# A decoder tower on one core: the loop of the engines over layers 1 to 4 written out layer by layer

## The chip, the cores and the metric

The kernel runs on one core of a Trainium2 chip. A core has five engines, each with its own instruction stream: TensorE (PE, matmuls; its weight loads are listed as PEld), VectorE (DVE), ScalarE (ACT), GpSimd (POOL) and SyncE (SP, which here only issues transfers). Engines wait for each other through semaphores. The metric is the device time of one execution in microseconds (us), as the median of several runs.

## The reference

Eight sequences of 256 tokens go through an embedding with a mask, one global causal attention, and six local layers (`DEPTH = 6`, numbered 0 to 5 here). Everything is in float32, width 256, 16 heads of 64.

```python
h = take(weight * (mask_u < 0.9) / 0.9, ids)              # 8 x 256 x 256
h = h + global_attention(layernorm(h))                    # causal, rotary, 16 heads
x = layernorm(h)
for i in range(6):                                        # local layers
    q, k, v = split(shift_tokens(x) @ Wqkv[i])            # 256 -> 3 x 1024
    q, k = l2norm(q) * q_scale[i], l2norm(k) * k_scale[i] # then rotary with scales
    x = local_attention(q, k, v) @ Wo[i] + x              # each token sees itself and 64 back
    xn = layernorm(shift_tokens(x)) * g[i] + b[i]
    a, gate = split(xn @ W1[i] + b1[i])                   # 256 -> 2 x 682
    x = (a * gelu(gate)) @ W2[i] + b2[i] + x              # 682 -> 256
return h + x
```

## The kernel before

The state of all eight sequences stays on the chip (`xT`), and the work goes in steps. A step handles four sequences at once, each in another phase: the projection to q, k, v of sequence s (`b.q`), the attention of sequence s - 1 (`b.a`), layer norm and first MLP product of s - 2 (`b.f`), second MLP product of s - 3 (`b.d`). Across the border of two layers the phases overlap in the same way. So there are eight steps for the global attention, eight for each of the six local layers, numbered 0 to 7 in the layer, and three at the end that drain the phases. To keep float32 accuracy, most products are done as three matmuls on high and low halves (`Wh`, `Wl`, `xsh`, `xsl`).

Every engine runs the same list of steps, through `bodies(eng, body)`, and what an engine does in a step is written out by hand in its own `local_step`. Nothing else sets the order: an engine's instructions stand in the program as its `local_step` calls them, and waits on semaphores keep the engines together. The values that a step waits for are counts, such as `NCH * b.n_q + c + 1`, that grow with the number of the step.

In the list, `eng.Fori` is a loop at run time: a branch on the engine and a register that holds the loop's index. Where an index is such a register, each value that a wait needs, and each address that depends on it, is worked out by register instructions ahead of the instruction that uses it. Where it is a number of Python's, they are constants of the program. In the kernel before:

- steps 0, 1, 2 and 7 of layer 0, and steps 0, 1 and 2 of layer 5, are written out with constants;
- steps 3 to 6 of layer 0 (line 323), and 3 to 7 of layer 5 (line 311), are loops over the sequence with a constant layer;
- layers 1 to 4 are one outer loop (line 326) over the layer, which holds steps 0, 1, 2 written out, an inner loop over steps 3 to 6 (line 311), and step 7 written out; all of them have the layer in a register.

Steps 0, 1 and 7 also convert the next weights (`cut_qkv`, `cut_wo`, `cut_w1`) and so have somewhat more work than steps 3 to 6. SP loads the weights from a loop of its own over the layers (line 427).

Lines that come up below, by engine. TensorE: transposes of q and k (497), projection (477 to 479), marker matmul ahead of the local scores (527), transposes of the probabilities (549), values (569), output projection (592 to 595), second MLP product (651). DVE: copy of kT (1207), masked scores and their maxima (1217), gated product (1334), addition of the attention (1356), addition of the MLP (1373).

Of the kernel before, what the change touches and what calls it, by code (L numbers as in the profile page):

```python
# [27 lines left out]
DEPTH, WINDOW = 6, 64  # L28
# [77 lines left out]
def tower_kernel(nc, ids, emb_w, emb_u, wq, wk, wv, bqkv, wo, bo, l_wqkv, l_qk_scale, l_wo, l_par,  # L106
# [7 lines left out]
    with ctx:  # L114
# [167 lines left out]
        def bodies(eng, body):  # L282

            def g(q, a, f):
                body(Body(Stage("G", q, 0), None if a is None else Stage("G", a, 0),
                          None if f is None else Stage("G", f, 0), None,
                          q, 0 if a is None else a, 0, 0, 0 if f is None else f))

            def l(layer, s, before="L"):
                n = SEQS * layer + s  # L290
                prev = "L" if before == "L" else "G"
                if isinstance(s, int) and s == 0:
                    a, f = Stage(prev, SEQS - 1, layer - 1), Stage(prev, SEQS - 2, layer - 1)
                elif isinstance(s, int) and s == 1:
                    a, f = Stage("L", 0, layer), Stage(prev, SEQS - 1, layer - 1)
                else:
                    a, f = Stage("L", s - 1, layer), Stage("L", s - 2, layer)
                n_f = 0 if f.kind == "G" else n - 2
                if f.kind == "G" or (isinstance(n, int) and n == 2):
                    d, n_d = None, 0  # L300
                elif isinstance(s, int) and s < 3:
                    d, n_d = Stage("L", SEQS - 3 + s, layer - 1), n - 3
                else:
                    d, n_d = Stage("L", s - 3, layer), n - 3
                body(Body(Stage("L", s, layer), a, f, d, SEQS + n, SEQS + n - 1, n_f, n_d, SEQS + n - 2))

            def rest(layer, end):
                l(layer, 0)
                l(layer, 1)
                l(layer, 2)  # L310
                with eng.Fori(3, end) as s:
                    l(layer, s)

            g(0, None, None)
            g(1, 0, None)
            g(2, 1, 0)
            with eng.Fori(3, SEQS - 1) as s:
                g(s, s - 1, s - 2)
            g(SEQS - 1, SEQS - 2, SEQS - 3)
            l(0, 0, "G")  # L320
            l(0, 1, "G")
            l(0, 2)
            with eng.Fori(3, SEQS - 1) as s:
                l(0, s)
            l(0, SEQS - 1)
            with eng.Fori(1, DEPTH - 1) as layer:
                rest(layer, SEQS - 1)
                l(layer, SEQS - 1)
            rest(DEPTH - 1, SEQS)
            n = SEQS * DEPTH  # L330

            def last(seq):
                return Stage("L", seq, DEPTH - 1)
            body(Body(None, last(SEQS - 1), last(SEQS - 2), last(SEQS - 3),
                      SEQS + n, SEQS + n - 1, n - 2, n - 3, SEQS + n - 2))
            body(Body(None, None, last(SEQS - 1), last(SEQS - 2), SEQS + n, SEQS + n, n - 1, n - 2, SEQS + n - 1))
            body(Body(None, None, None, last(SEQS - 1), SEQS + n, SEQS + n, n, n - 1, SEQS + n))
# [112 lines left out]
        def _(pe):  # L450
# [361 lines left out]
            pe.wait_ge(a_e, SEQS)  # L812
            pe.wait_ge(a_n, SEQS)
            bodies(pe, body)
            def restore(i, e):

# [12 lines left out]
        def _(act):  # L829
# [289 lines left out]
            act.wait_ge(qz_zeroed, 1)  # L1119
            keep_norm(SEQS - 1)  # L1120
            bodies(act, body)
            def restore(i, e):
                act.wait_ge(pe_y, 2 * i + e + 1)
# [6 lines left out]
        def _(dve):  # L1130
# [418 lines left out]
            dve.wait_ge(a_e, SEQS)  # L1549
            dve.wait_ge(a_n, SEQS)  # L1550
            bodies(dve, body)
            dve.wait_ge(v_out, SEQS * DEPTH)
            dve.wait_ge(s_hb, 16)
# [167 lines left out]
```

## Time and profile before

| | us |
|---|---|
| median of 3 runs (3334.76 to 3335.28) | 3335.09 |
| the profiled execution's own time | 3334.14 |
| its span, first to last instruction | 3332.3 |
| TensorE busy | 3150.5 (95%) |
| DVE busy | 2701.5 (81%) |
| ACT busy | 2306.7 (69%) |
| POOL busy | 1808.6 (54%) |

The span lies inside the profiled execution's time; what is around it is the start and the end of the program. Busy shares are means over the whole span; matmuls overlap, so a busy TensorE is not TensorE at its best. A wait is named by the instruction that waited and the one that released it; "issue" stands where the engine was idle and the profile shows nothing that it waited for. The granted clock of TensorE is given as a share of its full 2.4 GHz.

### The profile page before, as it was taken

The numbers are of one execution on the slowest core, as the hardware profiler recorded it, in microseconds if no ns is written. First come the engines' busy times: TensorE is split into PE (matmuls) and PEld (weight loads), VectorE is DVE, ScalarE is ACT, GpSimd is POOL, SyncE is SP. The second block draws the span as 40 slices with busy tenths as digits, with TensorE's granted clock in tenths as the row PEclk, the third lists the DMA queues.
The fourth block names the chain that finished last, engine by engine and source line by source line (L and its number), as shares of the span: only waits on it lengthen the run. The fifth ranks groups of instructions, "written<-read, shape, count | busy, mean of one in ns | idle before, by whom it ended". The sixth has DMA issues, their size and how long they took to land.

```text
span 3332.3 us, 86878 instructions
## 1 busy us (share of the span) xinstructions
PE 3150.5 (95%) x28720; PEld 2747.1 (82%) x28720; DVE 2701.5 (81%) x7976; ACT 2306.7 (69%) x6773; POOL 1808.6 (54%) x1101
## 2 busy tenths in 40 slices
PE   3899998899999999999999999999999999999997
PEld 2777776788888888888888888888888888888886
DVE  6787888888888888878888888888887888888874
ACT  3566666767677777777676767777776768776764
POOL 5321125755567564667555675646675556755550
PEclk9999999999999999999999999999999999999998
DMA  4000011000010000100000100001000001000001
GB/s 117 5 5 4 6 35 48 2 1 0 0 43 32 10 0 0 33 25 28 1 0 7 38 31 10 0 0 33 25 28 1 0 7 37 32 9 0 0 0 51
DMA packets 45098, 58.79 MB, mean 18 GB/s; under 512 B 15632, under 2 KB 32012, under 8 KB 44696
## 3 DMA queue, kind: packets, MB, share of 16 engines
q1 hardware_dynamic: 43288, 51.11, 5.0%
q0 software_dynamic: 1536, 4.20, 0.5%
q8 instruction: 151, 2.47, 0.3%
q14 instruction: 123, 1.01, 0.1%
HBM read 51.10 MB, written 4.19 MB: 17 GB/s over the span
## 4 chain that ended last, share of the span: by engine, by line
PE 70%; DVE 13%; issue 8%; ACT 7%; DMA 0%; POOL 0%; DVEq 0%; ACTq 0%; POOLq 0%; SPq 0%
PE A L477 8%; PE A L479 7%; PE A L478 7%; PE A L651 7%; PE T L497 5%; PE S L524 4%; PE O L569 4%; PE T L549 4%; PE S L592 3%; PE S L594 3%; PE S L595 3%; PE S L639 2%; DVE Pr L1256 2%; PE O L574 2%; DVE t L1278 2%
## 5 line engine op out<-in xcount | busy, mean ns | idle before, releaser
L1576 POOL TENSOR_TENSOR qr<-qr,t 128x512 f32<-128x512 f32 x448 | 585.0, 1306 | 1063.3 <-DVE t L1278 1063.3
L917 ACT ACTIVATE Pr<-Pr,nm 128x128 f32<-128x128 f32 x1536 | 594.4, 389 | 228.4 <-DVE nm L1217 228.2
L477 PE MATMUL A<-Wh,xsh 128*128 128x512 f32 x1344 | 570.2, 424 | 10.7 <-DVE xT L1373 9.6
L479 PE MATMUL A<-Wh,xsl 128*128 128x512 f32 x1344 | 532.5, 396 | 0.0
L478 PE MATMUL A<-Wl,xsh 128*128 128x512 f32 x1344 | 532.4, 396 | 0.0
L1585 POOL TENSOR_TENSOR rn<-ssq,minus_half 128x32 f32<-128x32 f32 x96 | 520.8, 5425 | 0.0
L1597 POOL TENSOR_TENSOR qr<-qr,rn 128x512 f32<-128x512 f32 x384 | 446.0, 1191 | 7.5
L1256 DVE TENSOR_TENSOR Pr<-Pr,rr 128x512 f32<-128x512 f32 x448 | 434.1, 1009 | 7.7
L1217 DVE CUSTOM_DVE_ANT_0 Pr<-S,mk 128x128 f32<-128x128 f32 x1792 | 402.2, 284 | 21.0 <-issue 20.7
L1274 DVE TENSOR_TENSOR qr<-raw,tab 128x512 f32<-128x512 f32 x448 | 378.7, 845 | 9.3 <-ACT raw L850 9.3
L1278 DVE TENSOR_TENSOR t<-raw,tab 128x512 f32<-128x512 f32 x448 | 361.5, 807 | 0.0
L927 ACT ACTIVATE PT<-T 128x512 f32<-128x512 f32 x448 | 246.5, 598 | 158.2 <-PE T L549 156.8
L849 ACT ACTIVATE sq<-A 128x512 f32<-128x512 f32 x384 | 226.0, 588 | 150.2 <-PE A L479 143.2
L477 PEld LDWEIGHTS A<-Wh,xsh 128*128 128x128 f32 x1344 | 253.9, 189 | 73.6 <-issue 17.3
L569 PE MATMUL O<-PT,V 128*64 128x128 f32 x1792 | 283.7, 295 | 22.9 <-ACT PT L927 16.3
L479 PEld LDWEIGHTS A<-Wh,xsl 128*128 128x128 f32 x1344 | 253.8, 189 | 60.4
L850 ACT ACTIVATE raw<-A 128x512 f32<-128x512 f32 x448 | 262.8, 588 | 49.0 <-PE A L479 38.0
L478 PEld LDWEIGHTS A<-Wl,xsh 128*128 128x128 f32 x1344 | 254.5, 189 | 42.9
L917 ACT ACTIVATION_READ_ACCUMULATOR Pr<-Pr,nm 128x1 f32 x1536 | 288.5, 188 | 0.0
L1269 DVE TENSOR_REDUCE ssq<-sq 128x8 f32<-128x512 f32 x384 | 260.2, 678 | 24.2 <-ACT raw L850 23.1
L549 PE MATMUL T<-idf,Pr 128*128 128x128 f32 x1792 | 240.7, 275 | 29.5 <-DVE Pr L1256 17.5
L651 PE MATMUL A<-G,W 128*128 128x256 f32 x1152 | 264.3, 379 | 0.7 <-DVE G L1334 0.7
(157 smaller groups left out, 8329.8 us busy)
## 6 DMA issues: line engine op xcount, KB each, us to landing
Wraw<-in_l_wqkv SPq DMA_DIRECT2D x72, 256.0 KB, 3.0
W1raw<-in_l_w SPq DMA_DIRECT2D x6, 1408.0 KB, 6.0
Wo<-in_l_wo SPq DMA_DIRECT2D x6, 1024.0 KB, 5.6
W<-in_l_w SPq DMA_DIRECT2D x6, 640.0 KB
kept<-hT SPq DMA_DIRECT2D x8, 256.0 KB, 2.5
qr<-kept SPq DMA_DIRECT2D x1, 2048.0 KB, 7.8
tab<-in_tab_l SPq DMA_DIRECT2D x6, 256.0 KB, 3.2
Wraw<-in_wq SPq DMA_DIRECT2D x4, 256.0 KB, 6.0
```

Source lines behind the costliest of these rows:

```text
L477: mm(ps[:, :], xsh[:, k, toks], Wh[:, k, kind, cols], start=(k == 0 and b.q.kind == "L"), stop=False)
L478: mm(ps[:, :], xsh[:, k, toks], Wl[:, k, kind, cols], start=False, stop=False)
L479: last = mm(ps[:, :], xsl[:, k, toks], Wh[:, k, kind, cols], start=False, stop=(k == KD - 1))
L569: mm(to[:, 0:P], V[:, 0, cols], p[:, 0, :], start=True, stop=True)
L651: last = mm(A[1][:, o * SEQ:(o + 1) * SEQ], W2[:, m, o * P:(o + 1) * P], G[:, m, :], start=(m == 0), stop=(m == MT - 1))
L917: last = f(x, x, ACT.Exp, bias=nm[:, u % 2, i:i + 1], scale=-1.0, accum_out=rs[:, u % 2, i:i + 1])
L1217: return v.tensor_tensor_reduce(to, of, mask, -1.0, 3e38, ALU.add, ALU.min, least_to)
L1256: v.tensor_tensor(x, x, r[:, :, a, :, None].to_broadcast((P, 2, TT, P)), ALU.mult).then_inc(v_p, 1)
L1278: v.tensor_tensor(t2[:, slot % 2, :].rearrange("p (h x d) -> p h x d", x=2, d=32), r.rearrange("p (h x d) -> p h x d", x=2, d=32)[:, :, :: ...
L1576: p.tensor_tensor(chunk(slot), chunk(slot), t2[:, slot % 2, :], ALU.add).then_inc(g_add, 1)
L1585: p.tensor_tensor(rn[:, half, :], ssq[:, half, :], minus_half[:, 0:1].to_broadcast((P, 4 * 8)), ALU.pow).then_inc(g_rn, 1)
L1597: p.tensor_tensor(x, x, rn[:, half, i * 8:(i + 1) * 8, None].to_broadcast((P, 8, DH)), ALU.mult).then_inc(g_rot, 1)
```

## The change

In `bodies`, the outer loop over layers 1 to 4 becomes a loop of Python: the four layers are written into the program one after the other, on TensorE, ACT, DVE and POOL alike. `rest(layer, SEQS - 1)` keeps its inner `eng.Fori(3, end)` over the sequences, so each layer has an inner loop of its own at a place of its own in the program. SP's loop is not touched.

```diff
@@ -323,7 +323,7 @@
             with eng.Fori(3, SEQS - 1) as s:
                 l(0, s)
             l(0, SEQS - 1)
-            with eng.Fori(1, DEPTH - 1) as layer:
+            for layer in range(1, DEPTH - 1):
                 rest(layer, SEQS - 1)
                 l(layer, SEQS - 1)
             rest(DEPTH - 1, SEQS)
```

On TensorE, the end of step 7 in the kernel before, with the branch back to the start of the outer loop, and behind it the start of layer 5:

```order
L592 MATMUL S<-OTh,Woh 128x256
L594 MATMUL S<-OTl,Woh 128x256
L595 MATMUL S<-OTh,Wol 128x256
L326 REGISTER_ALU
L326 COMPARE_AND_BRANCH
L497 MATMUL T<-idf,qr 128x128 x8
L651 MATMUL A<-G,W 128x256 x6
```

The same place between layers 1 and 2 in the changed kernel:

```order
L592 MATMUL S<-OTh,Woh 128x256
L594 MATMUL S<-OTl,Woh 128x256
L595 MATMUL S<-OTh,Wol 128x256
L497 MATMUL T<-idf,qr 128x128 x8
L651 MATMUL A<-G,W 128x256 x6
L527 MATMUL S<-idb 128x64
```

The branch and its register instruction are gone, and the transposes of step 0 follow the output projection of step 7 directly.

On DVE, the start of step 0 in the outer loop of the kernel before (ISA rows with a line alone are register instructions too; `xT` is the state, `kT` the transposed keys, `S` the scores):

```order
L1356 TENSOR_TENSOR xT<-xT,S 128x2x256
L326 UNCONDITIONAL_BRANCH
L326 ISA
L1206 REGISTER_ALU
L1207 COPY kT<-T 128x512
L1163 REGISTER_ALU
L1169 TENSOR_TENSOR xsl<-xT,xsh 128x256 x2
L1212 ISA
L1213 REGISTER_ALU
L1214 MEMSET gate 128x1
```

The start of step 0 of layer 2 in the changed kernel:

```order
L1289 TENSOR_SCALAR ssq<-ssq 128x32
L1329 TENSOR_TENSOR OTl<-O,OTh 128x512
L1356 TENSOR_TENSOR xT<-xT,S 128x2x256
L1207 COPY kT<-T 128x512
L1169 TENSOR_TENSOR xsl<-xT,xsh 128x256 x2
L1214 MEMSET gate 128x1
```

The work is the same and in the same order; the register instructions between are gone. This is also how steps 0 to 2 of layer 5 and step 7 of layer 0 stand in the kernel before.

## Rows read from the trace of the kernel before

**Rows 1.** The page: an engine's busy time; the chain that ended last, by engine.
```profile
PE 3150.5 (95%) x28720; PEld 2747.1 (82%) x28720; DVE 2701.5 (81%) x7976; ACT 2306.7 (69%) x6773; POOL 1808.6 (54%) x1101
...
PE 70%; DVE 13%; issue 8%; ACT 7%; DMA 0%; POOL 0%; DVEq 0%; ACTq 0%; POOLq 0%; SPq 0%
```

**Rows 2.** Timeline of TensorE, start and length: the mark of layer 0's step 7.
```profile
908.63 0.19 PE L527 MATMUL S<-idb 128*128 128x64 bf16 x1
```

**Rows 3.** Windows (stretch, its length, engines' busy us): step 4 of layers 1, 5.
```profile
core 0: us, PE busy (x) PEld busy (x) DVE busy (x) ACT busy (x) POOL busy (x), PEclk, DMA share, GB/s
...
1195.95:1251.77 55.82, 55.54 (x518) 49.14 (x516) 46.28 (x135) 40.02 (x117) 31.07 (x20) 1.00 0.00 0
...
3021.43:3077.24 55.81, 55.53 (x517) 49.15 (x516) 46.26 (x135) 40.01 (x117) 31.07 (x20) 1.00 0.00 0
```

**Rows 4.** Lines 326, 311: TensorE's branches, ns min/median/max (PEldq: its sequencer).
```profile
L326 PEldq COMPARE_BRANCH  x4: 76/3387/3580, 1415.7 to 2787.3; - x4
...
L311 PEldq COMPARE_BRANCH  x21: 76/208/227, 1189.8 to 3238.5; - x21
```

**Rows 5.** Timeline of TensorE, layers 1 to 2; idle time before it in brackets.
```profile
1419.38 1.09 PE L497 MATMUL T<-idf,qr 128*128 128x128 f32 x8 [1.45 <-issue]
```

**Rows 6.** Timeline of DVE at the same place.
```profile
1421.92 0.69 DVE L1207 COPY kT<-T 128x512 f32<-128x512 f32 x1 [3.26 <-issue]
```

**Rows 7.** Windows: step 7 with the next layer's step 0, layers 0 to 4.
```profile
908.63:1024.80 116.17, 112.90 (x1033) 98.30 (x1032) 97.23 (x275) 85.79 (x240) 76.55 (x43) 1.00 0.12 36
1363.39:1481.39 118.00, 113.39 (x1033) 98.33 (x1032) 98.09 (x275) 85.79 (x240) 76.67 (x43) 1.00 0.12 35
1820.00:1938.68 118.68, 113.63 (x1033) 98.41 (x1032) 98.05 (x275) 85.76 (x240) 76.66 (x43) 1.00 0.12 36
2278.59:2396.38 117.79, 113.21 (x1033) 98.33 (x1032) 97.40 (x275) 85.75 (x240) 76.64 (x43) 1.00 0.12 36
2734.99:2851.02 116.03, 112.45 (x1034) 98.29 (x1032) 97.66 (x275) 85.71 (x240) 77.05 (x43) 1.00 0.12 35
```

**Rows 8.** Windows: step 7 of layer 0, of layer 4; step 0 of layer 5.
```profile
908.63:966.04 57.41, 56.21 (x517) 49.07 (x516) 48.43 (x135) 43.80 (x121) 34.90 (x20) 1.00 0.21 62
...
2734.99:2792.83 57.84, 56.22 (x518) 49.06 (x516) 48.79 (x135) 43.80 (x121) 35.40 (x20) 1.00 0.20 61
2792.83:2851.02 58.19, 56.23 (x518) 49.23 (x516) 48.87 (x140) 41.91 (x119) 41.65 (x24) 1.00 0.03 9
```

**Rows 9.** Windows: steps 1, 2 of layer 1; step 2 of 3; steps 1, 2 of 5.
```profile
1024.80:1082.48 57.68, 55.77 (x517) 49.14 (x516) 46.38 (x132) 44.28 (x121) 38.02 (x24) 1.00 0.10 37
1082.48:1140.14 57.66, 55.69 (x517) 49.22 (x516) 49.29 (x136) 40.02 (x118) 38.55 (x24) 1.00 0.04 14
...
1996.38:2055.33 58.95, 56.98 (x517) 50.20 (x516) 48.89 (x136) 40.01 (x118) 38.82 (x24) 0.97 0.05 14
...
2851.02:2908.23 57.21, 55.75 (x518) 49.12 (x516) 45.98 (x132) 44.40 (x121) 38.28 (x24) 1.00 0.11 37
2908.23:2965.62 57.39, 55.68 (x518) 49.22 (x516) 48.84 (x136) 40.14 (x117) 38.58 (x24) 1.00 0.04 14
```

**Rows 10.** TensorE's waits in steps 4.7, 0.7, 5.0, 1.1, 5.1, 1.2, 5.2 (layer.step).
```profile
PE S L592 <- DVE G L1334: 0.6, 1, 0.6
...
PE S L592 <- DVE G L1334: 0.2, 1, 0.2
...
PE A L477 <- DVE xT L1373: 0.7, 1, 0.7
...
PE T L549 <- DVE kT L1207: 1.6, 1, 1.6
...
PE T L549 <- DVE kT L1207: 1.1, 1, 1.1
...
PE A L477 <- DVE xT L1373: 1.7, 1, 1.7
...
PE A L477 <- DVE xT L1373: 1.4, 1, 1.4
```

## The prediction

> **What bounds the kernel now.** I read the busy shares and the chain that ended last first: TensorE (PE) works 95% of the span, the chain lies 70% on it, 13% on VectorE (DVE), and 8% on "issue", time in which the next instruction had not reached its engine [rows 1]. So a gain must come out of the few per cent in which TensorE stands still, and the change touches only loop control and the registers that feed waits and addresses.
>
> The second view was a ruler. Each local step issues one small matmul of line 527 in front of each unit's scores; the first of the four in a step marks it [rows 2]. I call the stretch from one step's mark to the next one's by the step's number 0 to 7 in its layer; the next step's first transposes and the first half of its second MLP product (line 651) fall into the end of it. Between marks stand the windows.
>
> Steps 3 to 6 are the inner loop and take 55.82 us each in layer 1, where the layer is a register, and 55.81 in layer 5, where it is a constant [rows 3]. A register layer therefore costs nothing in the inner loop, and I count that loop at zero. Its cover is that each of these steps is TensorE's own work (55.5 us busy of 55.8). If the cover went, the two rows would differ already.
>
> That leaves steps 7, 0, 1 and 2 of layers 1 to 4, and the program has their twins already: layer 0's step 7 and layer 5's steps 0 to 2 are written out with constants in the kernel before, and the order lists of the changed kernel have them in layers 1 to 4 instruction for instruction. So the price of every edit can be read as the difference of two stretches of one trace.
>
> **The change part by part.** *Back edges of the outer loop.* Three are taken (layers 1 to 2, 2 to 3, 3 to 4); the fourth falls through. The branch on TensorE's sequencer takes 76 ns falling through and 3.4 to 3.6 us when taken, the inner loop's at most 0.23 us [rows 4]. TensorE then idles 1.45 us before the transposes of line 497, with "issue" as the cause [rows 5], and DVE 3.26 us before line 1207 [rows 6]. Not all of that ends in the time, since the engines' slack overlaps. So I take steps 7 and 0 as a pair: 118.00, 118.68 and 117.79 us with the edge taken, 116.03 without (layers 4 to 5) [rows 7]. 354.47 - 3 x 116.03 = 6.38 us. From below, an edge is worth TensorE's 1.45 us less the 0.7 of a wait behind it that the late start had hidden (DVE's addition of the MLP, line 1373, in layer 5's step 0 [rows 10]): 0.75 each, 2.2 in all. From above, DVE's whole 3.26 each, 9.8 in all. Below nothing is excluded: the fall-through row is there. I take 6.4, since the pair holds all engines.
>
> The Trainium skill (Runtime: NRT & Kernel Launch, section "Instruction fetch mechanics") says that instructions stream in sequentially in blocks, and that a taken branch to a place outside the resident blocks waits for a DMA fetch. The outer edge agrees (3.4 us), the inner one does not wait at all (0.2 us), so on this kernel the rule splits the two loops; by it the sum is the same, and it has one use against the change, which is the third rival below.
>
> *Step 7 with constants.* 57.84 us with a register (layer 4, falling through), 57.41 with constants (layer 0) [rows 8]. The cause is seen: TensorE waits 0.6 us for DVE's gated product (line 1334) in the one and 0.2 in the other [rows 10], DVE having fewer register instructions in its queue. 4 x 0.43 = 1.72. Low end 0 (TensorE could come early and wait the 0.43 again at line 1373), high end 1.72.
>
> *Step 0 with constants.* Layer 1's step 0 is reached without an edge, with a register: its pair with layer 0's step 7 took 116.17 [rows 7]; both with constants would be 57.41 + 58.19 = 115.60 [rows 8]. Gain 0.57, between 0 and 0.57. The other three layers' step 0 is in the first term already, since its comparison has layer 5's.
>
> *Step 1.* 57.68 in layer 1 and within 0.02 of that in the other three (one row stands), against 57.21 in layer 5 [rows 9]: 4 x 0.47 = 1.88. TensorE waits there for DVE's copy of kT (line 1207), 1.6 us against 1.1 [rows 10]. Between 0 and the whole wait, 6.4; I take the twin.
>
> *Step 2.* 57.66 three times (one row stands) and 58.95 in layer 3, against 57.39 [rows 9]: 231.93 - 229.56 = 2.37. Of this, 3 x 0.27 and the same 0.27 in layer 3 are the shorter wait for line 1373 (1.7 to 1.4 us [rows 10]); the other 1.29 is layer 3's granted clock, 0.97 on average where the other steps have 1.00, thus a short stay at 1.2 in place of 2.4 GHz. It fell in the one of four equal steps with the 1.7 us wait, and layer 5's shorter wait had none, so I count it as gone. Between 0 and 1.7 x 4 + 1.29 = 8.1.
>
> *What is added.* Nothing but program text: four copies instead of one. Copies run once each, in a straight line, as layer 0's step 7 into layer 1 and layer 4's into layer 5 do now. The DMAs of weights come from SP's own loop, which stays; no wait is added and no instruction passes another.
>
> Sum: 6.38 + 1.72 + 0.57 + 1.88 + 2.37 = 12.92 us. The profiled execution took 3334.14 us (span 3332.3 and 1.84 around it): 3321.2. The median of the runs shown, 3335.09, is 0.95 above the profiled one, so I forecast a median of 3322.2, 0.39% less, and write 3322.
>
> **Rivals.** *Only the edges count.* The registers' gains are returned at the next wait, since DVE and TensorE pace each other at line 1373; the clock dip stays. For it: the 0.7 us wait at line 1373 in step 0 is the same in layer 1's register step and layer 5's constant step (one row stands [rows 10]). Against it: twins of steps 1 and 2 differ by 0.47 and 0.27 every time. 3335.09 - 6.38 = 3328.7, 0.19% less, which is "no change": 0.2% (6.7 us) is about what a measurement of this kernel can tell from none.
>
> *More than the twins.* Step 7 and step 0 both with constants stand nowhere together; DVE could come early enough to take away the 0.7 us at line 1373 in each of four layers: 2.8 us more, 3319.4. Against it: that wait follows TensorE's own scores by a fixed chain, and no twin shortened it.
>
> *The inner loops lose their place.* Five inner loops (layers 1 to 5) move in memory. If a loop's text no longer lay within the resident blocks, each of its taken edges would cost what the outer one does, 6.38 / 3 = 2.13 us; 3 edges in each of layers 1 to 4, 4 in layer 5. The change turns slower from 7 such edges on (12.92 / 2.13 = 6.1), so from three loops. Three loops of layers 1 to 4: 9 x 2.13 = 19.2, 3341.4. Against it: layer 0's, the layers' and layer 5's loops lie at three different places, none of their edges takes over 0.23 us [rows 4], and their windows moved no DMA at all (0 GB/s [rows 3]).
> The same section of the Trainium skill says "The IRAM is only 2 cache lines", of 256 instructions each; a step of TensorE has 516 weight loads and 517 or 518 matmuls, so by that sentence every inner edge would wait already, and the rows differ from it; by the sizes that the section gives ahead of it (2048 instructions on TensorE) the loops fit, as the rows say.
>
> *It does nothing:* straight code would stall at block borders as much as the edge did. Against it: the two straight passages of today show no such idle row. 3335.
>
> **How the numbers follow.** Forecast 0.79, more than the twins 0.07, edges alone 0.08, loops lose their place 0.03, nothing 0.03. Faster by over 0.2%: 0.79 + 0.07 and a good third of the edges-alone case, 0.89; within 0.2%: the rest of that case and nothing, 0.08; slower: 0.03. The forecast's own range is 3320 to 3325 (one or two short falls of the clock at 1.3 us each above, step 0 below). The low ends of the terms together (edges at 2.2, the rest nothing) would be 3332.9, the high ends (9.8 + 1.7 + 0.6 + 6.4 + 8.1 = 26.6) 3308.5; both need every twin to mislead. For 8 in 10 I reach from 3318 (the second rival) to 3328 (just short of the first).
>
> **What would show it.** In the profile after: windows of steps 7 and 0 together of 115 to 116 us for every layer, steps 1 and 2 at 57.2 and 57.4 in all layers, steps 3 to 6 at 55.8; no idle row "issue" at line 497 or line 1207 where a layer begins; waits at lines 1334, 1207 and 1373 as in the twins. Wrong would be: a step 3 to 6 above 55.9 or a taken inner branch over 1 us (third rival); step 0 of each layer grown by what step 7 lost (first rival); idle "issue" rows of TensorE inside steps 0 to 2 (the last).

## The result, and the profile after

The median went from 3335.09 us (3334.01 to 3336.54, 7 runs) to 3324.21 us (3322.4 to 3325.9, 7 runs): a ratio of 0.9966, 95% interval 0.9956 to 0.9976, so 0.34% faster. The forecast was 3322.2.

The profiled execution of the changed kernel took 3325.90 us (span 3324.1); it is the slowest of the seven. The page of the profile, in the lines that answer to [rows 1] (busy times, a queue that carries instructions, chain by engine):

```profile
PE 3148.2 (95%) x28720; PEld 2747.1 (83%) x28720; DVE 2694.8 (81%) x7976; ACT 2306.0 (69%) x6773; POOL 1808.6 (54%) x1101
...
q8 instruction: 142, 2.33, 0.3%
...
PE 70%; DVE 13%; ACT 9%; issue 7%; DMA 0%; POOL 0%; DVEq 0%; ACTq 0%; POOLq 0%; SPq 0%
```

Busy times are what they were, as the work is the same. The queue of instructions, q8, moved 151 packets before, so the four copies cost no more fetching than the one text did in its four trips. "Issue" on the chain fell from 8 to 7%. The prediction took these 8% for instructions that had not reached their engine; with 7% left where the layers' loop is gone, most of it is something else, which the profile does not name.

Where the time went stands in four windows, before and then after: from the start to layer 0's step 1, layers 1 to 4, layer 5, and the end. (Layer 0's steps 1 to 7, between the first two, take 392.63 us in both.) Columns as in [rows 3]. Of the kernel before:

```profile
0.00:573.41 573.41, 470.32 (x3986) 388.18 (x3987) 446.37 (x1530) 340.00 (x1123) 182.97 (x135) 0.99 0.10 27
966.04:2792.83 1826.79, 1788.89 (x16514) 1574.21 (x16512) 1514.34 (x4312) 1320.52 (x3784) 1110.87 (x657) 1.00 0.05 16
2792.83:3244.68 451.85, 445.31 (x4130) 393.28 (x4128) 373.46 (x1076) 325.90 (x940) 273.66 (x165) 1.00 0.02 8
3244.68:3332.34 87.66, 67.18 (x585) 59.30 (x583) 37.96 (x132) 37.62 (x109) 3.83 (x5) 0.89 0.14 49
```

Of the changed kernel:

```profile
0.00:574.61 574.61, 470.15 (x3987) 388.05 (x3987) 446.96 (x1530) 339.57 (x1123) 183.17 (x135) 0.99 0.10 27
967.24:2782.64 1815.40, 1785.36 (x16513) 1573.79 (x16512) 1507.71 (x4312) 1320.58 (x3784) 1110.34 (x657) 1.00 0.05 16
2782.64:3236.04 453.40, 446.79 (x4129) 394.34 (x4128) 373.13 (x1076) 325.79 (x940) 274.00 (x165) 1.00 0.03 8
3236.04:3324.09 88.05, 67.05 (x585) 58.72 (x583) 37.95 (x132) 37.59 (x109) 3.84 (x5) 0.88 0.14 49
```

Layers 1 to 4 lost 11.39 us. The other three stretches, whose program is the same, took 1.20, 1.55 and 0.39 us more. The 1.55 is read below; the 1.20 lies in the embedding, ahead of anything that was changed.

The steps, in the order of [rows 7 to 9]: four steps of layers 0 and 1, an inner step, and the pairs of steps 7 and 0 of layers 1 to 4 with the step 2 of layers 2 and 5 between them.

```profile
909.84:967.24 57.40, 56.20 (x517) 49.07 (x516) 48.42 (x135) 43.76 (x121) 34.90 (x20) 1.00 0.19 62
967.24:1025.44 58.20, 56.17 (x517) 49.17 (x516) 48.88 (x140) 41.87 (x119) 41.67 (x24) 1.00 0.03 10
1025.44:1082.65 57.21, 55.74 (x517) 49.12 (x516) 45.98 (x132) 44.38 (x121) 38.28 (x24) 1.00 0.10 37
1082.65:1140.05 57.40, 55.69 (x517) 49.22 (x516) 48.82 (x136) 40.11 (x118) 38.59 (x24) 1.00 0.05 14
1195.86:1251.68 55.82, 55.54 (x517) 49.14 (x516) 46.27 (x135) 39.98 (x117) 31.08 (x20) 1.00 0.00 0
1363.31:1478.86 115.55, 112.36 (x1033) 98.22 (x1032) 97.26 (x275) 85.64 (x240) 76.53 (x43) 1.00 0.12 36
1536.10:1595.04 58.94, 57.22 (x517) 50.38 (x516) 48.49 (x136) 40.23 (x118) 38.89 (x24) 0.97 0.04 13
1818.41:1934.02 115.61, 112.39 (x1033) 98.25 (x1032) 97.30 (x275) 85.64 (x240) 76.59 (x43) 1.00 0.11 36
2271.87:2387.42 115.55, 112.40 (x1033) 98.26 (x1032) 96.42 (x275) 85.65 (x240) 76.64 (x43) 1.00 0.11 36
2725.27:2840.82 115.55, 112.37 (x1034) 98.23 (x1032) 97.26 (x275) 85.65 (x240) 76.53 (x43) 1.00 0.12 36
2898.03:2956.99 58.96, 57.24 (x518) 50.34 (x516) 48.60 (x136) 40.22 (x118) 38.89 (x24) 0.97 0.05 13
```

Pairs of 115.55 to 115.61 where 115.60 was worked out, steps 1 and 2 at 57.21 and 57.40 for 57.21 and 57.39, inner steps unmoved but for one (55.93, read below). But step 2 of layers 2 and 5 took 58.94 and 58.96, at a mean granted clock of 0.97: the short stay at 1.2 GHz (a "fall of the clock" below) that the kernel before had once in layers 1 to 5, in layer 3, is here twice, in other layers.

TensorE's waits are those of the twins [rows 10], within 0.1 us. In layer 1 it waits for line 1334 in step 7, for line 1373 in step 0, for line 1207 in step 1 and for line 1373 in step 2:

```profile
PE S L592 <- DVE G L1334: 0.2, 1, 0.2
...
PE A L477 <- DVE xT L1373: 0.7, 1, 0.7
...
PE T L549 <- DVE kT L1207: 1.0, 1, 1.0
...
PE A L477 <- DVE xT L1373: 1.4, 1, 1.4
```

The place of the old back edge between layers 1 and 2, in the timeline of TensorE and then in that of DVE (beside [rows 5, 6]):

```profile
1417.21 1.04 PE L497 MATMUL T<-idf,qr 128*128 128x128 f32 x8
```

```profile
1418.29 0.69 DVE L1207 COPY kT<-T 128x512 f32<-128x512 f32 x1 [0.19 <-PE T L497]
```

Neither engine waits on "issue" there: no idle time is noted for TensorE, and DVE waits 0.19 us for TensorE's transposes. The inner loops' branches on TensorE's sequencer, in their five new places (the answer for line 311, to [rows 4]):

```profile
L311 PEldq COMPARE_BRANCH  x21: 76/207/208, 1189.7 to 3229.9; - x21
```

### The profile page after: what moved, and what is told of

It reads as the page before. It is cut to its first block, busy times and chain, and to the rows that moved or that the text cites. A ratio compares the mean times of both kernels' runs of the same rounds, so it can differ in the third digit from the quotient of the medians.

```text
span 3324.1 us, 84314 instructions
## 1 busy us (share of the span) xinstructions
PE 3148.2 (95%) x28720; PEld 2747.1 (83%) x28720; DVE 2694.8 (81%) x7976; ACT 2306.0 (69%) x6773; POOL 1808.6 (54%) x1101
## 4 chain that ended last, share of the span: by engine, by line
PE 70%; DVE 13%; ACT 9%; issue 7%; DMA 0%; POOL 0%; DVEq 0%; ACTq 0%; POOLq 0%; SPq 0%
PE A L477 9%; PE A L479 7%; PE A L478 7%; PE A L651 6%; PE T L497 4%; PE S L524 4%; PE T L549 4%; PE O L569 4%; PE S L592 3%; PE S L594 3%; PE S L595 3%; ACT Pr L917 2%; DVE Pr L1256 2%; PE S L639 2%; PE O L574 2%
## 5 line engine op out<-in xcount | busy, mean ns | idle before, releaser
L1256 DVE TENSOR_TENSOR Pr<-Pr,rr 128x512 f32<-128x512 f32 x448 | 441.7, 1026 | 7.7
```

Source lines behind the costliest of these rows:

```text
L1256: v.tensor_tensor(x, x, r[:, :, a, :, None].to_broadcast((P, 2, TT, P)), ALU.mult).then_inc(v_p, 1)
```

## Experiments

The theory to test was the prediction's: three back edges and, in steps 7, 0, 1 and 2, register instructions on the engine that TensorE waits for. Eleven runs were made, two of them repeats (e2 of the changed kernel, e10 of e4). Where a median of the kernel before is given, it is that of its runs beside them on the same chip.

**Loops of a single trip (e1).**

```diff
-            for layer in range(1, DEPTH - 1):
-                rest(layer, SEQS - 1)
-                l(layer, SEQS - 1)
+            for first in range(1, DEPTH - 1):
+                with eng.Fori(first, first + 1) as layer:
+                    rest(layer, SEQS - 1)
+                    l(layer, SEQS - 1)
```

> The four layers stand one after the other as in the changed kernel, but each inside a loop of a single trip, so that the layer is still a register and every register instruction of the kernel before remains; only the taken back edges are gone. If the gain is the sum of edges and constants (my theory), this kernel keeps the edges' part alone: about 6.4 us below the kernel before, 3328.7, with step 7 and the next step 0 at 116.0 to 116.2 us in every layer, step 1 at 57.7 and step 2 at 57.66. If the edges were all of it, it would equal the changed kernel, 3324. If the edges were nothing and the registers all, 3335.

Measured: 3324.01 us (before 3336.26), the changed kernel's time, and its steps. It did not test what it was made for, because the layer did not stay a register: TensorE's sequencer executed 1097 register instructions of the kind ALU_OP, the changed kernel's 1093, and the kernel before 1745 (counted in the traces). What the loop leaves is four more of them and a branch at each layer's end that is never taken (76 ns each on TensorE's sequencer), and that cost nothing that shows. Edges and registers had to be told apart otherwise (e5 to e8).

**The changed kernel again (e2), and without inner loops (e3).**

> The changed kernel once more. My theory: the steps repeat to 0.05 us, and what differs between executions is the number of short falls of the granted clock in a step 2 (1.3 to 1.65 us each) and some tenths to a us in the embedding. So times stand near 3322.4, 3324.2 and 3325.9, by none, one or two falls. Rival: the falls belong to certain layers (2 and 5) of this program, then the profile has them there again and the time is 3325.9 whenever it has two.

Measured: 3323.11 us (3322.0 to 3326.09). One fall of the clock, in layer 3's step 2; the others' step 2 at 57.40:

```profile
1535.61:1593.01 57.40, 55.69 (x517) 49.22 (x516) 48.83 (x136) 40.10 (x118) 38.59 (x24) 1.00 0.04 14
1989.15:2048.02 58.87, 57.15 (x517) 50.33 (x516) 48.48 (x136) 40.22 (x118) 38.90 (x24) 0.97 0.04 13
```

So the falls do not belong to a layer of the program; that rival is out. Nor do the times stand neatly at three values, as was expected.

For e3, `with eng.Fori(3, end) as s:` in `rest` became `for s in range(3, end):`.

> The inner loops over the sequences of layers 1 to 5 are written out too, so no loop is left in these layers and all values are constants. My theory: TensorE is the bound of steps 3 to 6 and the inner edge costs at most 0.23 us on its sequencer, hidden behind its queue; so these steps stay at 55.8 us and the time at 3324, within 2 us. Rival: registers and edges cost there too, as in steps 1 and 2 (0.27 to 0.47 us a step): 20 to 21 steps, 5 to 10 us less, 3314 to 3319. Second rival: text that runs once only must be fetched all the way and stalls somewhere: over 3326.

Measured: 3324.16 us. An inner step, here without loop or register:

```profile
1197.36:1253.18 55.82, 55.54 (x518) 49.14 (x516) 45.66 (x135) 40.14 (x117) 31.29 (x20) 1.00 0.01 1
```

DVE has 0.6 us less to do in it, and the step is as long as before: TensorE is its bound. Text that runs once costs next to nothing: TensorE idled 0.2 us on "issue" in step 1 of layers 1 and 4, and the time is the changed kernel's.

**Two trips of two layers (e5).**

```diff
-            for layer in range(1, DEPTH - 1):
-                rest(layer, SEQS - 1)
-                l(layer, SEQS - 1)
+            with eng.Fori(0, 2) as trip:
+                for layer in (2 * trip + 1, 2 * trip + 2):
+                    rest(layer, SEQS - 1)
+                    l(layer, SEQS - 1)
```

> Layers 1 to 4 as an outer loop of two trips with two layers written out in each: every index is a register, as in the kernel before, and one back edge is taken (layers 2 to 3) in place of three. Theory (edges 6.4 us, constants the rest): steps 7 and 0 together take 118 to 118.7 us at that edge and 116.0 to 116.2 at the borders of layers 1 to 2 and 3 to 4; steps 1 and 2 stay at 57.7 and 57.66 us; the time is 4.3 us below the kernel before. Rival (edges are all, the constants come to nothing): steps 1 and 2 at 57.2 and 57.4 here too, and about 3.6 us above the changed kernel.

Measured: 3334.23 us (before 3335.31; ratio 0.9997, 0.9987 to 1.0006), no difference that can be told. The pairs of steps 7 and 0 (layers 1 to 2 without an edge, 2 to 3 with it), step 1 of layer 2, step 2 of layer 1 and of layer 2:

```profile
1364.14:1480.70 116.56, 112.75 (x1034) 98.39 (x1032) 97.56 (x275) 85.72 (x240) 76.95 (x43) 1.00 0.12 36
1819.32:1937.77 118.45, 113.67 (x1034) 98.51 (x1032) 97.82 (x275) 85.73 (x240) 76.67 (x43) 1.00 0.12 36
...
1480.70:1538.40 57.70, 55.77 (x517) 49.20 (x516) 46.46 (x132) 44.25 (x121) 38.06 (x24) 1.00 0.10 36
1081.67:1140.89 59.22, 57.25 (x517) 50.39 (x516) 49.15 (x136) 39.99 (x118) 38.81 (x24) 0.97 0.05 14
1538.40:1596.06 57.66, 55.69 (x517) 49.26 (x516) 49.30 (x136) 40.00 (x118) 38.54 (x24) 1.00 0.04 14
```

Registers without an edge make the pair 116.56, above the 116.0 to 116.2 expected, so steps 7 and 0 owe about 1.0 us of a pair (116.56 - 115.55) to registers. An edge on top costs 118.45 - 116.56 = 1.89 here; in the kernel before 118.00, 118.68 and 117.79 [rows 7], thus 354.47 - 3 x 116.56 = 4.79 for three. The prediction had 6.38. The rival that constants come to nothing is out: steps 1 and 2 are as long as before. That the time hardly moved is so far as the trace tells it: layers 1 to 4 took 1825.70 us in this profile with two falls of the clock, against 1826.79 with one; two edges at 1.60 (4.79 / 3) would be 3.2 us and one fall gives half of it back. The expected 4.3 us had the edge too large and no falls. The profiled execution was the fastest of the ten (3331.80), so for the median this account is not shown.

**One engine alone keeps the loop (e6 TensorE, e7 DVE, e8 ACT).** In the changed kernel (e6; e7 has `nc.vector` and e8 `nc.scalar` in place of `nc.tensor`):

```diff
-            for layer in range(1, DEPTH - 1):
+            def layer_work(layer):
                 rest(layer, SEQS - 1)
                 l(layer, SEQS - 1)
+            if eng is nc.tensor:
+                with eng.Fori(1, DEPTH - 1) as layer:
+                    layer_work(layer)
+            else:
+                for layer in range(1, DEPTH - 1):
+                    layer_work(layer)
```

> The changed kernel, but TensorE alone keeps the outer loop of the kernel before (its branch, its registers); the other engines have the layers written out. Theory: TensorE's own stall at an edge is 1.45 us, of which 0.7 comes back at line 1373, so steps 7 and 0 together take 116.3 to 117.0 us at the three edges (115.6 without); TensorE's register instructions are hidden behind its queue of matmuls, so steps 1 and 2 stay at 57.2 and 57.4. Time 2 to 4 us above the changed kernel. Rival: TensorE's registers are what makes steps 1 and 2 long: 57.7 and 57.66 there.

> The changed kernel, but VectorE alone keeps the outer loop of the kernel before. Theory: VectorE is the engine that TensorE waits for at lines 1207, 1334 and 1373, so its register instructions are what makes steps 1, 2 and 7 long: 57.7, 57.66 and 57.8 us as in the kernel before; its stall of 3.26 us at an edge gives pairs of steps 7 and 0 of 117 to 118 us. Time 8 to 11 us above the changed kernel. Rival: ScalarE's registers are the cause; then steps 1 and 2 stay at 57.2 and 57.4 here.

> The changed kernel, but ScalarE alone keeps the outer loop of the kernel before. Theory: ScalarE is not waited for in steps 1 and 2 but through VectorE, and its stall at an edge (1.5 to 1.8 us) is the shortest and lies beside others' work; steps 1 and 2 stay at 57.2 and 57.4 us, the pairs of steps 7 and 0 at 115.6 to 116, the time within 2 us of the changed kernel. Rival: ScalarE's registers, the most of the three (314 in the outer loop's text against 206 and 197), delay the exponentials on which lines 1256 and 1373 wait: step 2 and step 7 long as in the kernel before, 4 to 6 us more.

Measured: e6 3328.44 us, e7 3336.90, e8 3324.61, all beside 3335.31 for the kernel before (e7's ratio 1.0003, 0.9993 to 1.0012). Of e6, the three pairs with an edge, then steps 1 and 2 of layer 1:

```profile
1362.43:1479.48 117.05, 113.03 (x1034) 98.38 (x1032) 96.85 (x275) 85.66 (x240) 76.20 (x43) 1.00 0.12 36
1817.42:1934.75 117.33, 113.05 (x1033) 98.42 (x1032) 96.87 (x275) 85.65 (x240) 76.00 (x43) 1.00 0.12 36
2274.12:2390.97 116.85, 112.86 (x1033) 98.38 (x1032) 96.96 (x275) 85.64 (x240) 76.25 (x43) 1.00 0.12 36
1024.61:1081.77 57.16, 55.77 (x518) 49.21 (x516) 46.04 (x132) 44.37 (x121) 38.29 (x24) 1.00 0.11 37
1081.77:1139.18 57.41, 55.70 (x518) 49.24 (x516) 48.83 (x136) 40.14 (x118) 38.59 (x24) 1.00 0.04 14
```

Of e7, the first pair with an edge, step 1 of layer 1 and step 2 of layer 4; of e8, the first pair and step 1 of layer 1:

```profile
1364.56:1482.83 118.27, 113.06 (x1033) 98.44 (x1032) 97.26 (x275) 85.66 (x240) 76.65 (x43) 1.00 0.12 35
...
1024.40:1082.08 57.68, 55.75 (x517) 49.16 (x516) 46.31 (x132) 44.26 (x121) 38.11 (x24) 1.00 0.10 36
2456.31:2513.97 57.66, 55.69 (x518) 49.27 (x516) 49.31 (x136) 39.99 (x118) 38.54 (x24) 1.00 0.04 14
```

```profile
1362.82:1478.65 115.83, 112.37 (x1034) 98.23 (x1032) 98.12 (x275) 85.73 (x240) 76.73 (x43) 1.00 0.12 36
...
1024.86:1082.16 57.30, 55.75 (x518) 49.12 (x516) 46.06 (x132) 44.41 (x121) 38.28 (x24) 1.00 0.11 37
```

DVE's loop alone brings back everything: steps 1 and 2 within 0.02 us, the edges (pairs of 118.27, 117.89 and 117.88), and the time of the kernel before. That is 12.7 us above the changed kernel, past the 8 to 11 expected; its profile has three falls of the clock. TensorE's loop alone has its edge (351.23 - 3 x 115.55 = 4.6 us for three) and no register cost: steps 1 and 2 are those with constants. An edge of TensorE alone thus costs 1.5 us, where the prediction's lower bound had 0.75 and e6's expectation 0.7 to 1.4: the wait of 0.7 us behind it is gone, but step 7 grew by 1.55 to 1.82 us, more than TensorE's idle time before line 497. ACT's loop, with the most register instructions of the three (2798 ALU_OP against 1921 on DVE and 1745 on TensorE), costs 0.1 us in a step 1 and 0.1 to 0.3 in a pair. And the edges lie beside each other: TensorE's alone 4.6 us, DVE's alone some 4.4 (354.04 - 3 x 116.56, if the pair's registers are all DVE's), all engines' together 4.8. So to write out one of the two engines alone would have saved some 0.4 us at the edges at most.

That an engine waits for instructions at an edge fits the trace of before: while the first one held TensorE's sequencer (1415.7 to 1419.2 us), one packet of 16 KB moved on q8 and one of 8 KB on q14, the queues of instructions; during an inner loop's branch (1189.8 to 1190.5) none did. No run changed the length of a loop's text alone, so from which length on an edge stalls is not shown.

**Register instructions by place (e9).** The kernel before with one edit in `maxima` on DVE:

```diff
-                dve.wait_ge(pe_s, n + 1)
                 dve.wait_ge(pe_pt, least(part(b, u - 1, 0)))
                 dve.wait_ge(v_gm, 9 * n if b.a.kind == "G" else n + 8 * UNITS * SEQS)
+                dve.wait_ge(pe_s, n + 1)
                 v.memset(gate[:, :], 0.0).then_inc(v_gm, 1)
```

> The kernel before (outer loop kept, all registers kept) with one edit on VectorE: of the three waits ahead of the maxima, that for the scores stands last in place of first. In the trace of before the register instructions of the other two waits (lines 1212 and 1213) stand behind the wait for the scores, and the first maximum starts 1.54 us after a step's mark, in the changed kernel 1.30. Theory: a register instruction costs only where it stands behind a wait that ends late; then this edit gives 0.24 us in each of steps 0, 1 and 2 of layers 1 to 4 (step 1 at 57.45, step 2 at 57.42), 2.9 us in all, and nothing in steps 3 to 6. Rival: the register instructions cost by their number, wherever they stand: steps 1 and 2 stay at 57.7 and 57.66, no gain. Second rival: this place is all of it: steps 1 and 2 at 57.2 and 57.4.

Measured: 3336.69 us (before 3336.22; ratio 1.0003, 0.9994 to 1.0013): no gain. Steps 1 and 2 of layer 1:

```profile
1025.76:1083.53 57.77, 55.80 (x517) 49.16 (x516) 46.36 (x132) 44.36 (x121) 38.19 (x24) 1.00 0.11 37
1083.53:1141.07 57.54, 55.69 (x517) 49.22 (x516) 49.17 (x136) 40.02 (x118) 38.41 (x24) 1.00 0.04 14
```

The first maximum started 1.44 us after the mark, not 1.30, as the moved wait became an instruction of its own (990 EVENT_SEMAPHORE instructions on DVE's sequencer for 855); step 2 gained 0.12, step 1 lost 0.07 to 0.15. Neither the theory's 0.24 nor the second rival's whole came. That DVE's register instructions cost 0.26 to 0.48 us in a step is shown by e7; at which of their places is not settled.

**TensorE's wait in step 2, shorter and longer (e4, e10, e11).** In the changed kernel's `local_step` on DVE, e4 (and e10, the same again) puts `add_ffn` ahead of `scale_p(b, 0)`; e11 puts it behind `variance`:

```diff
+                if b.d:
+                    add_ffn(b)
                 if b.a:
                     scale_p(b, 0)
-                if b.d:
-                    add_ffn(b)
```

and e11:

```diff
-                if b.d:
-                    add_ffn(b)
                 if ffn:
                     gate_biases(b)
                 if b.f:
                     variance(b)
+                if b.d:
+                    add_ffn(b)
```

> The changed kernel with one move on VectorE: the addition of the MLP (line 1373) stands ahead of the first scaling of the probabilities, which waits for ScalarE's exponentials, in place of behind it. My theory of the falls of the clock: they come in step 2 where TensorE waits 1.4 us for line 1373. With the addition early this wait should be near 0, step 2 near 56.0 and step 0 near 57.5, and the falls in layers' step 2 gone: 5 x 1.4 + 5 x 0.7 = 10.5 us less, 3314, and less spread between executions. Rival: the scaling then comes 1.45 us later and TensorE waits for it at its transposes of the probabilities instead (line 549): no gain or a loss, up to 0.5 us in each of 40 steps, 3324 to 3344; the falls of the clock follow the new wait if it is as long.

> The changed kernel with the addition of the MLP ahead of the first scaling, once more. Theory: without TensorE's wait of 1.4 us in step 2 the granted clock has no short fall in the steps of layers 1 to 5; so again none there in the profile, step 2 at 57.2 in all five layers, and a median of 3319 to 3321 with little spread. Rival: the earlier profile had none by luck (the changed kernel's profiles have one or two in five step 2's): one or two now, at 58.7 to 59.

> The changed kernel with the addition of the MLP (line 1373) moved the other way, behind the gate biases and the variance, some 1.8 us later on VectorE. TensorE then waits for it about 3.2 us in step 2, 2.5 in step 0, and up to 1 us in every other step with an MLP. Theory of the falls: a longer wait of TensorE brings a fall of the clock more often; so falls in most step 2's and step 0's of layers 1 to 5, each 1.3 to 1.7 us on top of the wait: steps 0 and 2 at 60 to 62 us, the time 30 to 60 us above the changed kernel. Rival: falls have nothing to do with the wait's length and stay at one or two in the layers, with the waits alone added: 20 to 35 us.

Measured: e4 3319.83 us (before 3336.26; ratio 0.9954, 0.9940 to 0.9968), e10 3319.98 (0.9951, 0.9935 to 0.9968): faster than both kernels, 3.3 us below the changed one as it ran beside e4 (e2). Step 0 and step 2 of layer 1 in e4, and what TensorE waits for in step 2:

```profile
966.36:1024.04 57.68, 56.33 (x518) 49.24 (x516) 47.46 (x140) 41.91 (x119) 41.02 (x24) 1.00 0.03 10
1081.26:1138.47 57.21, 55.85 (x517) 49.24 (x516) 48.91 (x136) 40.03 (x118) 37.89 (x24) 1.00 0.04 14
```

```profile
PE O L569 <- DVE xf L1306: 0.8, 1, 0.8
PE A L639 <- ACT raw L850: 0.3, 1, 0.3
```

The wait of 1.4 us for line 1373 is gone, but waits of 0.8 and 0.3 us took its place, so step 2 won 0.19 us and not 1.4; step 0 won 0.5. Five layers at 0.7 are 3.5 us; the expected 10.5 took waits for gains. None of the ten step 2's of e4 and e10 had a fall of the clock. Each of the two had one where the changed kernel has none, though: in the first of the steps that drain the phases, behind a wait of 0.6 us for line 1256 (granted clock 0.50 from 3237.5 to 3239.5 us in e4). That is the rival's fall that follows the new wait, in one place.

e11: 3409.62 us, 85 above the changed kernel and past the 30 to 60 expected. Step 2 of layer 1, then its steps 3 and 4, and TensorE's wait in steps 2 and 3:

```profile
1094.37:1154.92 60.55, 57.23 (x517) 50.39 (x516) 49.35 (x136) 40.21 (x117) 38.86 (x24) 0.97 0.04 13
1154.92:1212.01 57.09, 55.69 (x517) 49.22 (x516) 45.45 (x135) 39.98 (x117) 31.01 (x20) 1.00 0.01 2
1212.01:1270.66 58.65, 57.25 (x518) 50.34 (x516) 45.80 (x135) 39.99 (x117) 31.24 (x20) 0.97 0.00 0
```

```profile
PE A L477 <- DVE xT L1373: 3.0, 1, 3.0
...
PE A L477 <- DVE xT L1373: 1.1, 1, 1.1
```

With a wait of 3.0 us all five step 2's of layers 1 to 5 had a fall; with 1.1 us at the same place 15 of 24 steps 3 to 6 (layers 0 to 5), each 1.56 us longer than one without (58.65 to 57.09). In steps 7, 0 and 1 the wait came out at 1.0 us, where 2.5 had been expected for step 0, and 4 of 15 had a fall; falls in most step 0's did not come. So in layers 1 to 5 the falls do follow this wait.

## Why the prediction was right, and where it was not

*The method held.* Twins in the trace of before gave each step's length with constants: 115.60, 57.21 and 57.39 against 115.55 to 115.61, 57.20 to 57.24 and 57.40 measured. Without the falls of the clock the terms of the sum are 11.63 (12.92 - 1.29); the windows of layers 1 to 4 give 1826.79 - 1.29 to 1815.40 - 1.54, that is 11.64. That they agree to 0.01 is luck, as single terms were off by 0.1 to 0.2 us either way.

*The edges' term was mis-sized.* 6.38 us held 1.6 us that are not edges: layers 4 to 5 were compared, and there step 0 has constants. e5 puts the edges at 4.79 and the constants of steps 7 and 0 at 4 x 1.01 = 4.04 in place of 1.72 + 0.57. The sum was hardly hurt (8.83 for 8.67), since all of step 0's gain was in one term or the other. But the first rival rested on it: edges alone would have been 3330.3, not 3328.7.

*The clock was wrong.* Layer 3's fall was counted as gone because layer 5's shorter wait had none. One step is no evidence: with the 1.4 us wait, 8 of 33 step 2's had a fall (the changed kernel 2, e1 1, e2 1, e3 2, e6 1, e8 1, of five each; none in layer 5 of before, e5 and e7); with 1.6 to 1.7 us 7 of 17 (before 1, e5 2, e7 3, of four each; e9 1 of five). That is too few to tell the two apart. The profiled execution had one in layers 1 to 4 and one in layer 5, 3.1 us against none expected; with the embedding's 1.2 and the end's 0.4 this is what separates 3325.9 from 3321.2. For the median there is no trace of each run; its 2.0 us above the forecast are of the size of one fall and some tenths, which is argued and not shown. The forecast's own range allowed one or two such falls.

*The rivals.* Edges alone: out by e5 and e7. More than the twins: step 0 and 7 with constants together took 115.55, 0.05 less than the sum, and the 0.7 us wait at line 1373 stayed. The inner loops losing their place: no inner branch over 0.21 us on TensorE, and on DVE the next instruction stood at most 0.28 us behind its branch. Nothing at all: out by the time. Two of the signs that the prediction named as wrong did show, and small: step 3 of layer 2 took 55.93 us (above 55.9, also in e2), and in step 1 of layers 1 and 2 TensorE idled 0.2 to 0.3 us on "issue". Together they cost some 0.1 us; what caused them was not tested.

*The Trainium skill's* section "Instruction fetch mechanics" (Runtime: NRT & Kernel Launch) gives taken branches as one reason "why kernels prefer full unrolling where possible". The outer loop agrees, 4.8 us for three edges. The inner loops gave nothing: written out in e3, 16 taken edges fewer, the time stayed at 3324. On TensorE the branch's row tells the two apart, 3.3 to 3.6 us against 0.2. On DVE it does not: the outer branch's row is as short as an inner one's, and the stall is the idle time of the instruction behind it (3.26 us [rows 6]). The answer for line 326 on DVE, before:

```profile
L326 DVEq COMPARE_BRANCH  x4: 43/63/63, 1418.1 to 2789.6; - x4
```

## What to carry to other kernels

Look for a twin: a stretch in the same trace that already has the form the change would give. Differences between twins priced this change to 0.1 us, but only when both sides of the comparison differ in one thing; a pair that also differs in its constants puts two causes in one term. A loop's registers cost on the engine that others wait for, and its back edge where the engine stands idle behind the branch; where neither holds, as in the inner loops here, writing it out brings nothing. Look for that idle time on every engine, as the branch's own row can hide it. A wait's length is not what its removal will bring.

## What the runs showed of the hardware

- A taken branch of the outer loop held TensorE's sequencer 3.3 to 3.6 us (3330, 3444 and 3580 ns in the kernel before), that of an inner loop 0.2. On DVE the outer branch's row is 63 ns, but its sequencer's next instruction began 3.4 to 3.8 us behind it; in the inner loops it was 0.4 at most. The engines' stalls at the edges lie beside each other: 4.6 us for TensorE's three alone, some 4.4 for DVE's, 4.8 for all engines'.
- In layers 1 to 5, TensorE's granted clock fell for a short stay in a wait for line 1373 or just behind it: 1.0 to 1.6 us lost each time. In step 2 the falls were the more frequent the longer the wait was: none of ten in e4 and e10 where it was gone, 8 of 33 at 1.4 us, 7 of 17 at 1.6 to 1.7, 5 of 5 at 3.0. But the length alone does not tell: 1.1 us brought 15 of 24 in e11, and the wait of 0.9 to 1.1 us for line 1207 in the changed kernel's step 1 none of five. Falls behind other waits stand in layer 0's step 1 and in the drain of all the traces. What else decides stays open.
- A loop of one trip cost no more than its branch that is not taken (76 ns on TensorE's sequencer in e1); its steps were those with constants.
